# Attention and feed-forward layer on one core: eight places for e and signs, and the row sums behind the next sign

## The chip, the cores and the metric

The kernel runs on one core of one Trainium2 chip. The metric is the device time of one execution in microseconds (us); a comparison of kernels is made from several executions of each.

## The reference

One transformer layer over x of shape 4 x 1024 x 256, in float32. Attention has 16 heads of 128 and rotary embedding, and an unusual softmax over signed scores:

```python
scores = jnp.where(causal, q @ k.T / sqrt(128), 0)      # per head, 1024 x 1024
max_v = jnp.max(jnp.abs(scores), axis=-1, keepdims=True)
sgn = jnp.sign(scores)
attn_w = sgn * jnp.exp(sgn * scores - max_v)
attn = attn_w / (jnp.sum(jnp.abs(attn_w), axis=-1, keepdims=True) + 1e-06)
out = (attn @ v) @ W_O + b_O                            # summed over heads
```

Both halves of the layer stand behind a layer norm and are added to x. The second is a gated feed-forward part of width 704 with integer weights: `down(silu(gate(x)) * up(x))`.

## The kernel before

The kernel is written per engine: each engine has its own program, and semaphores join them. A batch is 1024 rows; the four batches run one after the other. Within a batch the 16 heads go in four iterations (`it`) of four heads, and a head goes in eight tiles of 128 queries. Tile i of a head has i + 1 blocks of 128 keys, so tiles grow from 128 to 1024 keys. All matrix products are done as three products of a high and a low part, so each operand is split in two: ScalarE copies the high part, VectorE or GpSimd subtracts it to get the low part.

The work is a pipeline over slots, one tile to a slot; 32 slots make an iteration, and the first five slots stand ahead of the loop, so that the loop body runs from slot 5 to slot 36. All engines run the same numbering, and each engine's `slot` function writes its own order. In slot s:

- TensorE (PE): transposes of the weights of tile s-1, scores of tile s+2, then in even slots the output projection of a pair of tiles (`project_out`, `zp<-wo,zt`), in odd slots the product of weights and values (`weigh_values`, `zp<-wt,v_sb`), then a projection for the next head into the bank `mb`: of q or k in positions 0, 2, 4, 5 of a head, of v in positions 6, 7.
- ScalarE (ACT): the high part of z (`z_high`), the exponentials of tile s (`exps`, L606), the row sums of tile s-2 (`sums`, L611: the absolute value is written over that tile's signs, and the sum is accumulated beside it and read out by an instruction of its own), the high part of the transposed weights of tile s-1 (`wt_high`), the signs of the scores of tile s+2 (`signs`, L600), and the high part of the rotated q or k (`qk_high`).
- GpSimd (POOL): the rotary sum (`rotate_add`, L1024), the low part of q or k (`qk_low`, L1029, which waits for `qk_high`), the small addition to a pair's row sums (`denominators`, L1041), exponentials times signs of tile s (`weights`, L1036), and the causal mask on the signs of tile s+2 (`mask_signs`, L1017).
- VectorE (DVE): the accumulation of the output (L826), product with the signs and row maximum of tile s+1 (`maxima`, L805, which waits for the masked signs), low part of z (`z_low`, L723), the two rotation products (L768, L770), the weight split in some slots (L789, L723), reciprocals (L816, which wait for `denominators`), the negated maximum (L811) and the low part of the transposed weights (L723).

The exponentials and the signs of a tile lie in a ring of `E_RING` places in `e_sb` and `sg`. A place is free again when the tile's row sums are done: `signs(tile)` waits for `sum_done`, which starts at `E_RING`. So with four places the signs of tile s+2 wait for the sums of tile s-2. The places differ in size, and `E_AT` works them out from the ring's length. `denominators` waits for the same semaphore, with `E_RING` in its number.

In the last iteration of a batch the next batch's projections are not made: none of v from slot 16 on, none of q or k from slot 24 on. After it comes the feed-forward part, which isn't touched by the change.

Of the kernel before, what the change touches and what calls it, by code (L numbers as in the profile page):

```python
# [33 lines left out]
SLOTS = ITER_HEADS * TILES  # L34
# [28 lines left out]


SCORE_RING, TP_RING, RAW_RING, VRAW_RING, GU_RING, ACC_RING, Y_RING = 2, 2, 3, 1, 2, 4, 1
WS_RING, E_RING = 2, 4

E_AT = [sum(P * (TILES - E_RING + 1 + r) for r in range(i)) for i in range(E_RING + 1)]

# [26 lines left out]
def pj_at(slot, last):  # L96


    if slot < 0 or slot % TILES not in PJ_SLOTS or (last and slot >= SLOTS - TILES):
        return None  # L100
    head, c = slot // TILES + 1, PJ_SLOTS.index(slot % TILES)
    return 4 * head + c, head, c


def vp_at(slot, last):

    if slot < 0 or slot % TILES not in VP_SLOTS or (last and slot >= SLOTS // 2):
        return None
    head = slot // TILES
    pair, unit = head // 2 + 1, 2 * (head % 2) + VP_SLOTS.index(slot % TILES)  # L110
    return 4 * pair + unit, pair, unit


def build(nc, x, w_attn, biases, bo, rope_cos, rope_sin, mask, w_gu, w_dn, s_gu, s_dn, ident, out):
    with ExitStack() as ctx:
# [149 lines left out]
        def e_tile(tile):  # L265

            at = E_AT[tile % E_RING]
            return e_sb[:, at:at + P * (tile % TILES + 1)]

        def sg_tile(tile):  # L270

            at = E_AT[tile % E_RING]
            return sg[:, at:at + P * (tile % TILES + 1)]
# [307 lines left out]
        def _(act):  # L581
# [5 lines left out]
            def qk_high(n, c, ring):  # L587
                act.wait_ge(rot_done, n + 1)
                copy(qk[:, ring, c % 2, 0, HALF * (c // 2):HALF * (c // 2 + 1)], swp[:, c % RAW_RING, :]).then_inc(qk_hi, 1)

            def v_high(n, ring, unit):
                act.wait_ge(vraw_ready, n + 1)
                copy(v_sb[:, ring, 0, 2 * unit:2 * unit + 2, :], vraw[:, :, :]).then_inc(v_hi, 1)

            def signs(tile, it):

                keys = P * (tile % TILES + 1)
                act.wait_ge(sum_done, it * SLOTS + tile + 1)
                act.wait_ge(score_ready, it * SLOTS + tile + 1)
                nc.scalar.activation(sg_tile(tile), sc[:, tile % 2, 0:keys], ACT.Sign).then_inc(sign_ready, 1)  # L600

            def exps(tile, it):

                act.wait_ge(negmax_ready, it * SLOTS + tile + 1 + SCORE_RING)
                e = e_tile(tile)
                nc.scalar.activation(e, e, ACT.Exp, bias=neg_max[:, tile % TILES:tile % TILES + 1]).then_inc(exp_ready, 1)  # L606

            def sums(tile, it):

                act.wait_ge(w_ready, it * SLOTS + tile + 1)  # L610
                nc.scalar.activation(sg_tile(tile), e_tile(tile), ACT.Abs,  # L611
                                     accum_out=row_sum[:, tile % 16:tile % 16 + 1]).then_inc(sum_done, 1)

            def z_high(pr, it):

                act.wait_ge(z_ready, it * ITER_PAIRS + pr + 1)
                copy(zt[:, pr % 2, 0, :], zp[:, 0:256]).then_inc(z_hi, 1)

            def wt_high(tile, it):

                i = tile % TILES
                for n, first, count in tile_chunks(tile):
                    at = first + 1 - i % 2
                    act.wait_ge(tp_ready, it * ITER_CHUNKS + n + 1)
                    copy(wt[:, tile // 2 % 2, 0, at:at + count, P * (i % 2):P * (i % 2 + 1)],
                         tp[:, n % TP_RING, 0:P * count].rearrange("p (j n) -> p j n", n=P)).then_inc(wt_hi, 1)

            def slot(s, it, last):

                vp = vp_at(s - 2, last)  # L630
                if vp:
                    n, pair, unit = vp
                    v_high(it * ITER_VP + n, pair % 2, unit)
                if s % 2 == 0 and s >= 4 and not (last and s - 4 >= SLOTS):
                    z_high((s - 4) // 2, it)
                if not (last and s >= SLOTS):
                    exps(s, it)
                if s >= 2 and not (last and s - 2 >= SLOTS):
                    sums(s - 2, it)
                if s >= 1 and not (last and s - 1 >= SLOTS):  # L640
                    wt_high(s - 1, it)
                if not (last and s + 2 >= SLOTS):
                    signs(s + 2, it)
                pj = pj_at(s - 3, last)
                if pj:
                    n, head, c = pj
                    qk_high(it * ITER_PJ + n, c, head % 2)
# [22 lines left out]
            with act.Fori(0, BATCH) as b:  # L670
# [9 lines left out]
                for s in range(FIRST_SLOT):  # L680
                    slot(s, b * ITERS, False)
                with act.Fori(0, ITERS - 1) as g:
                    for s in range(FIRST_SLOT, FIRST_SLOT + SLOTS):
                        slot(s, b * ITERS + g, False)
                for s in range(FIRST_SLOT, LAST_SLOT + 1):
                    slot(s, b * ITERS + ITERS - 1, True)
                    for n, at in enumerate(FW_SPLIT_SLOTS):
                        if s == at:
                            ffn_weights_high(n, b)
                    if s == SLOTS:  # L690
                        norm_root(b * 4 + 2, 0)
                    if s == SLOTS + 2:
                        norm_high(b * 2 + 1, range(0, 2), LN2_BANKS[0])
# [444 lines left out]
```

## Time and profile before

| what | value |
| --- | --- |
| three runs, median (lowest to highest) | 2373.08 us (2366.03 to 2375.72) |
| the profiled execution, its own time | 2375.33 us |
| its span, first to last instruction | 2373.4 us |
| mean granted clock of TensorE | 0.975 of full |
| busy: PE, DVE, ACT, POOL | 92%, 83%, 72%, 72% |
| DMA | 134.77 MB, mean 57 GB/s |

The span is what the trace covers; the execution's own time has the little that lies around it. A busy share is a mean over the whole span, with the steady part of attention, its ends and the feed-forward part in it.

### The profile page before, as it was taken

The page shows a single profiled execution, that of the slowest core. Times are in us where ns is not written, and L with a number is a line of the kernel's source. Part 1 is how long each engine was busy: PE and PEld are TensorE (multiplying, and loading weights), DVE is VectorE, ACT ScalarE, POOL GpSimd, SP SyncE. Part 2 cuts the span into 40 slices and gives each one's busy share as a digit, 9 for nine tenths or more (in the row PEclk, how much of TensorE's full clock was granted, in tenths as well). Part 3 has the DMA queues.
Part 4 walks back from the last instruction along what each step waited for, and adds up shares of the span by engine and source line. Part 5 has one row for each costly group of instructions (what it writes and reads, how often), then busy time and mean ns, then how long its engine had stood idle before and what let it go on. Part 6 is the DMA issues. An engine that isn't in the chain of part 4 may idle for free.

```text
span 2373.4 us, 50177 instructions
## 1 busy us (share of the span) xinstructions
PE 2189.9 (92%) x14352; PEld 1965.2 (83%) x14352; DVE 1966.4 (83%) x4936; ACT 1713.1 (72%) x3651; POOL 1707.0 (72%) x1849
## 2 busy tenths in 40 slices
PE   5999999988899999998989999999798999999978
PEld 4888888877688888887768888888787888888867
DVE  6888889985788888898479898889757889888974
ACT  3887878883488787888358787788745878788863
POOL 3888878872588888886268888788526888788842
PEclk8999999999899999999989999999898999999989
DMA  4222222221222221222022222222202222122221
GB/s 126 52 57 49 56 57 56 53 67 45 55 57 57 53 57 50 55 57 81 27 69 54 51 54 55 57 54 55 72 27 71 57 57 54 48 56 52 57 67 36
DMA packets 83770, 134.77 MB, mean 57 GB/s; under 512 B 11936, under 2 KB 29984, under 8 KB 83488
## 3 DMA queue, kind: packets, MB, share of 16 engines
q1 hardware_dynamic: 83488, 131.29, 20.9%
q8 instruction: 142, 2.33, 0.4%
q14 instruction: 140, 1.15, 0.2%
HBM read 59.94 MB, written 4.19 MB: 27 GB/s over the span
## 4 chain that ended last, share of the span: by engine, by line
PE 49%; issue 23%; DVE 14%; POOL 7%; ACT 5%; DMA 1%; DVEq 0%; ACTq 0%; POOLq 0%; SPq 0%
PE zp L383 17%; PE mb L383 15%; PE sc L383 10%; PE tp L442 6%; DVE e_sb L805 3%; DVE part L770 3%; POOL v_sb L1086 3%; DVE raw L768 2%; DVE wt L723 2%; ACT sg L600 2%; ACT e_sb L606 1%; POOL e_sb L1036 1%; POOL sg L1017 1%; DVE zt L723 1%; DVE acc L826 1%
## 5 line engine op out<-in xcount | busy, mean ns | idle before, releaser
L1036 POOL TENSOR_TENSOR e_sb<-e_sb,sg 128x128 f32<-128x128 f32 (+7 forms) x512 | 698.5, 1364 | 170.8 <-ACT e_sb L606 170.8
L383 PE MATMUL sc<-qk 128*128 128x512 f32 (+2 forms) x2304 | 558.1, 369 | 18.8 <-DVE neg_max L811 16.1
L383 PE MATMUL zp<-wt,v_sb 128*128 128x256 f32 x3840 | 516.6, 288 | 18.0 <-DVE acc L826 17.9
L383 PEld LDWEIGHTS zp<-wt,v_sb 128*128 128x128 f32 x3840 | 499.5, 196 | 31.7 <-issue 16.6
L805 DVE CUSTOM_DVE_ANT_0 e_sb<-sc,sg 128x128 f32<-128x128 f32 (+7 forms) x512 | 383.9, 750 | 96.9 <-POOL sg L1017 94.2
L383 PEld LDWEIGHTS sc<-qk 128*128 128x128 f32 x2304 | 379.1, 191 | 72.8 <-DVE neg_max L811 18.1
L723 DVE TENSOR_TENSOR wt<-tp,wt 128x512 fp32r<-128x512 f32 (+3 forms) x768 | 400.4, 548 | 42.5 <-ACT wt L583 35.3
L606 ACT ACTIVATE e_sb<-e_sb,neg_max 128x128 f32<-128x128 f32 (+7 forms) x512 | 397.4, 776 | 36.6 <-DVE neg_max L811 36.6
L583 ACT ACTIVATE wt<-tp 128x512 fp32r<-128x512 f32 (+3 forms) x768 | 347.3, 488 | 88.9 <-PE tp L442 83.6
L600 ACT ACTIVATE sg<-sc 128x128 bf16<-128x128 f32 (+7 forms) x512 | 334.1, 652 | 102.9 <-PE sc L383 102.1
L1024 POOL TENSOR_TENSOR swp<-swp,part 128x512 f32<-128x512 f32 x256 | 333.6, 1303 | 73.3 <-DMA swp<-raw 73.1
L1029 POOL TENSOR_TENSOR qk<-swp,qk 128x512 fp32r<-128x512 f32 x256 | 367.3, 1435 | 23.5 <-ACT qk L583 7.8
L383 PE MATMUL mb<-xt,wqkv 128*128 128x512 f32 x1440 | 378.5, 399 | 0.0
L442 PE MATMUL tp<-id_sb,e_sb 128*128 128x128 f32 x2304 | 341.4, 276 | 29.5 <-issue 13.7
L1017 POOL TENSOR_TENSOR sg<-sg,mask_sb 128x128 bf16<-128x128 bf16 x512 | 242.5, 474 | 163.9 <-ACT sg L600 162.3
L611 ACT ACTIVATE sg<-e_sb 128x128 bf16<-128x128 f32 (+7 forms) x512 | 346.7, 677 | 0.0
L442 PEld LDWEIGHTS tp<-id_sb,e_sb 128*128 128x128 f32 x2304 | 271.5, 141 | 67.3 <-issue 22.7
L383 PEld LDWEIGHTS mb<-xt,wqkv 128*128 128x128 f32 x1440 | 259.3, 192 | 43.4
L383 PE MATMUL zp<-wo,zt 128*128 128x256 f32 x1536 | 233.6, 288 | 54.8 <-DVE zt L723 54.6
L383 PEld LDWEIGHTS zp<-wo,zt 128*128 128x128 f32 x1536 | 204.8, 190 | 78.0 <-DVE zt L723 44.1
L583 ACT ACTIVATE zt<-zp 128x256 fp32r<-128x256 f32 x256 | 97.5, 381 | 199.3 <-PE zp L383 199.3
L826 DVE SCALAR_TENSOR_TENSOR acc<-zp,rinv,acc 128x256 f32<-128x256 f32 x512 | 222.3, 475 | 19.2 <-issue 13.4
(76 smaller groups left out, 2851.9 us busy)
## 6 DMA issues: line engine op xcount, KB each, us to landing
swp<-raw SPq DMA_DIRECT2D x512, 128.0 KB, 2.3
w_stage<-w_attn SPq DMA_DIRECT2D x136, 256.0 KB, 3.2
e_sb<-x SPq DMA_DIRECT2D x5, 1024.0 KB, 5.6
bias_sb<-biases SPq DMA_DIRECT2D x34, 130.0 KB, 2.2
acc<-x SPq DMA_DIRECT2D x4, 1024.0 KB, 5.7
out<-acc SPq DMA_DIRECT2D x8, 512.0 KB, 3.5
swp<-w_gu SPq DMA_DIRECT2D x8, 352.0 KB, 3.3
raw<-w_gu SPq DMA_DIRECT2D x8, 352.0 KB, 5.5
```

Source lines behind the costliest of these rows:

```text
L383: last = nc.tensor.matmul(dst, stat[a], mov[c], start=start and n == 0, stop=stop and n == 2, skip_group_check=not check)
L442: last = nc.tensor.transpose(tp[:, n % TP_RING, P * j:P * (j + 1)], e_tile(tile)[:, P * k:P * (k + 1)], id_sb[:, :])
L583: return nc.scalar.activation(dst, src, ACT.Copy)
L600: nc.scalar.activation(sg_tile(tile), sc[:, tile % 2, 0:keys], ACT.Sign).then_inc(sign_ready, 1)
L606: nc.scalar.activation(e, e, ACT.Exp, bias=neg_max[:, tile % TILES:tile % TILES + 1]).then_inc(exp_ready, 1)
L611: nc.scalar.activation(sg_tile(tile), e_tile(tile), ACT.Abs, accum_out=row_sum[:, tile % 16:tile % 16 + 1]).then_inc(sum_done, 1)
L723: return nc.vector.tensor_tensor(dst, whole, high.bitcast(F32), ALU.subtract)
L805: nc.vector.tensor_tensor_reduce(e_tile(tile), sc[:, tile % 2, 0:keys], sg_tile(tile), SCORE_SCALE, 0.0, ALU.mult, ALU.max, row_max[:, i:i ...
L1017: nc.gpsimd.tensor_tensor(diag, diag, mask_sb[:, :], ALU.mult).then_inc(sign_masked, 1)
L1024: nc.gpsimd.tensor_tensor(swp[:, ring, :], swp[:, ring, :], part[:, ring, :], ALU.add).then_inc(rot_done, 1)
L1029: nc.gpsimd.tensor_tensor(qk[:, ring, c % 2, 1, at], swp[:, c % RAW_RING, :], qk[:, ring, c % 2, 0, at].bitcast(F32), ALU.subtract).then_i ...
L1036: nc.gpsimd.tensor_tensor(e, e, sg_tile(tile), ALU.mult).then_inc(w_ready, 1)
```

## The change

The ring gets eight places, one for each tile of a head. In ScalarE's slot the row sums of tile s-2 move from in front of the high parts of the transposed weights to behind the signs of tile s+2. `E_AT` then gives tile i a place of i + 1 blocks, 36 blocks in all in place of 26.

```diff
-WS_RING, E_RING = 2, 4
+WS_RING, E_RING = 2, 8
...
                 if not (last and s >= SLOTS):
                     exps(s, it)
-                if s >= 2 and not (last and s - 2 >= SLOTS):
-                    sums(s - 2, it)
                 if s >= 1 and not (last and s - 1 >= SLOTS):
                     wt_high(s - 1, it)
                 if not (last and s + 2 >= SLOTS):
                     signs(s + 2, it)
+                if s >= 2 and not (last and s - 2 >= SLOTS):
+                    sums(s - 2, it)
                 pj = pj_at(s - 3, last)
                 if pj:
                     n, head, c = pj
```

The first place to look at is ScalarE in slot 11 (position 3 of the second head): the exponentials of tile 3 with 512 keys, the sums of tile 1 with 256, the signs of tile 5 with 768. Before:

```order
L606 ACTIVATE e_sb<-e_sb,neg_max 128x512
L611 ACTIVATE sg,row_sum<-e_sb 128x256
L624 REGISTER_ALU
L583 ACTIVATE wt<-tp 128x3x128
L600 ACTIVATE sg<-sc 128x768
L588 REGISTER_ALU
L583 ACTIVATE qk<-swp 128x512
```

Now:

```order
L606 ACTIVATE e_sb<-e_sb,neg_max 128x512
L624 REGISTER_ALU
L583 ACTIVATE wt<-tp 128x3x128
L600 ACTIVATE sg<-sc 128x768
L611 ACTIVATE sg,row_sum<-e_sb 128x256
L588 REGISTER_ALU
L583 ACTIVATE qk<-swp 128x512
```

The sums have gone from ahead of the copy of the transposed weights to between the signs and the high part of q or k.

The second place is ScalarE in slot 5 (position 5 of the first head), the first of the loop body, where the sums have 512 keys and the signs 1024. Before:

```order
L606 ACTIVATE e_sb<-e_sb,neg_max 128x768
L610 REGISTER_ALU
L611 ACTIVATE sg,row_sum<-e_sb 128x512
L624 ISA
L583 ACTIVATE wt<-tp 128x4x128
L624 REGISTER_ALU
L583 ACTIVATE wt<-tp 128x128
L600 ACTIVATE sg<-sc 128x1024
L588 ISA
L583 ACTIVATE qk<-swp 128x512
```

Now:

```order
L606 ACTIVATE e_sb<-e_sb,neg_max 128x768
L624 ISA
L583 ACTIVATE wt<-tp 128x4x128
L624 REGISTER_ALU
L583 ACTIVATE wt<-tp 128x128
L600 ACTIVATE sg<-sc 128x1024
L610 REGISTER_ALU
L611 ACTIVATE sg,row_sum<-e_sb 128x512
L588 ISA
L583 ACTIVATE qk<-swp 128x512
```

Here, too, the sums now stand between the signs and the high part of q or k. The work of TensorE, VectorE and GpSimd keeps its order. The third place is GpSimd in slot 13 (position 5 of the second head) and at the start of slot 14. Its queue reads so, with what each instruction waits for:

```order
L1024 TENSOR_TENSOR swp<-swp,part 128x512 [waits swap_in1,raw_ready]
L1036 TENSOR_TENSOR e_sb<-e_sb,sg 128x768 [waits exp_ready]
L1016 REGISTER_ALU
L1017 TENSOR_TENSOR sg<-sg,mask_sb 128x128 [waits sign_ready]
L1029 TENSOR_TENSOR qk<-swp,qk 128x512 [waits qk_hi]
L1041 TENSOR_TENSOR den<-row_sum,eps_sb 128x2 [waits sum_done]
L1036 TENSOR_TENSOR e_sb<-e_sb,sg 128x896 [waits exp_ready]
```

Nothing moved in it but a register instruction, which now stands ahead of the small addition (L1041).

## Rows read from the trace of the kernel before

**Rows 1.** The page: busy us (share of the span) and instructions of each engine.

```profile
PE 2189.9 (92%) x14352; PEld 1965.2 (83%) x14352; DVE 1966.4 (83%) x4936; ACT 1713.1 (72%) x3651; POOL 1707.0 (72%) x1849
```

**Rows 2.** Groups by line and shape: xcount | busy, mean ns | idle before <-releaser.

```profile
L383 PE MATMUL zp<-wo,zt 128*128 128x256 f32 x1536 | 233.6, 288 | 54.8 <-DVE zt L723 54.6
```

**Rows 3.** Timeline, head 1, positions 4 to 6: start, length, engine, operation [idle <-releaser].

```profile
804.13 0.87 DVE L826 SCALAR_TENSOR_TENSOR acc<-zp,rinv,acc 128x256 f32<-128x256 f32 x2
...
804.37 0.43 POOL L1017 TENSOR_TENSOR sg<-sg,mask_sb 128x128 bf16<-128x128 bf16 x1
...
804.99 1.09 DVE L805 CUSTOM_DVE_ANT_0 e_sb<-sc,sg 128x896 f32<-128x896 f32 x1
...
808.72 0.81 DVE L723 TENSOR_TENSOR wqkv<-w_stage,wqkv 128x512 fp32r<-128x512 f32 x1
...
809.08 1.61 POOL L1029 TENSOR_TENSOR qk<-swp,qk 128x512 fp32r<-128x512 f32 x1
...
812.38 0.86 PE L383 MATMUL mb<-wqkv,xt 128*128 128x256 f32 x5 [0.23 <-DVE part L770]
```

**Rows 4.** Timeline, head 1, positions 2 to 4, ScalarE and GpSimd.

```profile
797.89 0.42 ACT L611 ACTIVATE sg<-e_sb 128x256 bf16<-128x256 f32 x1
...
798.20 0.21 ACT L611 ACTIVATION_READ_ACCUMULATOR sg<-e_sb 128x1 f32 x1
...
800.17 0.81 ACT L600 ACTIVATE sg<-sc 128x768 bf16<-128x768 f32 x1 [0.62 <-PE sc L383]
...
800.88 0.62 ACT L583 ACTIVATE qk<-swp 128x512 fp32r<-128x512 f32 x1
...
801.58 1.29 POOL L1029 TENSOR_TENSOR qk<-swp,qk 128x512 fp32r<-128x512 f32 x1
```

**Rows 5.** Timeline, head 0, positions 4 to 6, around the loop's back edge.

```profile
770.45 0.42 DVE L723 TENSOR_TENSOR zt<-zp,zt 128x256 fp32r<-128x256 f32 x1
...
771.00 0.97 PE L383 MATMUL zp<-wo,zt 128*128 128x256 f32 x6 [0.65 <-DVE zt L723]
...
772.88 0.64 ACT L611 ACTIVATE sg<-e_sb 128x512 bf16<-128x512 f32 x1
...
774.78 0.76 PE L442 MATMUL tp<-id_sb,e_sb 128*128 128x128 f32 x5 [1.42 <-issue]
...
777.02 1.02 ACT L600 ACTIVATE sg<-sc 128x1024 bf16<-128x1024 f32 x1 [0.78 <-PE sc L383]
...
777.94 0.62 ACT L583 ACTIVATE qk<-swp 128x512 fp32r<-128x512 f32 x1
...
778.64 1.30 POOL L1029 TENSOR_TENSOR qk<-swp,qk 128x512 fp32r<-128x512 f32 x1
```

**Rows 6.** Timeline, head 2, position 5, GpSimd and VectorE.

```profile
835.23 0.88 POOL L1017 TENSOR_TENSOR sg<-sg,mask_sb 128x128 bf16<-128x128 bf16 x1
...
836.52 1.07 DVE L805 CUSTOM_DVE_ANT_0 e_sb<-sc,sg 128x896 f32<-128x896 f32 x1
```

**Rows 7.** Timeline, from head 0 to head 1, positions 7 to 2.

```profile
786.29 0.42 DVE L805 CUSTOM_DVE_ANT_0 e_sb<-sc,sg 128x256 f32<-128x256 f32 x1 [0.64 <-POOL sg L1017]
...
789.24 0.17 DVE L816 RECIPROCAL rinv<-den 128x2 f32<-128x2 f32 x1 [0.33 <-POOL den L1041]
...
795.35 0.38 ACT L583 ACTIVATE zt<-zp 128x256 fp32r<-128x256 f32 x1 [2.12 <-PE zp L383]
...
795.59 0.08 DVE L805 DVE_READ_ACCUMULATOR2_ANT row_max<- 128x1 f32 x1
...
795.76 0.42 DVE L723 TENSOR_TENSOR zt<-zp,zt 128x256 fp32r<-128x256 f32 x1
...
796.42 0.76 PE L383 MATMUL zp<-wo,zt 128*128 128x256 f32 x5
```

**Rows 8.** Timeline, last iteration of a batch, from head 2 to head 3.

```profile
510.25 0.17 DVE L816 RECIPROCAL rinv<-den 128x2 f32<-128x2 f32 x1 [1.71 <-POOL den L1041]
...
511.12 0.33 PE L442 MATMUL tp<-id_sb,e_sb 128*128 128x128 f32 x1 [1.47 <-DVE wt L723]
```

## The prediction

> **What bounds the kernel now.** I read the page's busy times first, then the groups of matmuls by shape, then the timeline of all engines over one head of each kind, since the change reorders one engine and averages can't show what that moves. TensorE (PE) is busy for 92% of the span [rows 1]. I call the place of a slot in its head, s modulo 8, its position. In the steady part PE stands still only twice a head. Once, at position 4, it waits for the low part of z; over the run the projections of z waited 54.8 us, nearly all of it for VectorE [rows 2]. Once it waits, 0.23 us, for VectorE to leave the bank mb [rows 3]. So PE sets the pace, but VectorE (DVE) is level with it over long stretches, and GpSimd (POOL) is level with DVE: a maximum (L805) starts 0.19 us after its mask (L1017) has ended, 804.37 + 0.43 = 804.80 against 804.99, which is also where DVE's accumulation ends, 804.13 + 0.87 = 805.00 [rows 3]. ScalarE (ACT) has idle time, yet what it feeds to POOL goes out with no reserve: `qk_low` on POOL starts 0.70 us after `qk_high` on ACT started, at both places shown (800.88 to 801.58, and 777.94 to 778.64) [rows 4, 5]. The reader should look for this: which ACT instructions feed an engine that is itself waiting.
>
> **What the change does on ACT, and what it costs.** No instruction of work is added or taken away. The larger ring (8 places) only makes it legal to take the next sign before the sum of two tiles earlier: the sum that a sign waits for is now that of tile s-6, done four slots before. POOL gets a register instruction ahead of the small addition of row sums; the addition stands behind an operation of 1.3 us or more [rows 5], which hides it, so I put it at nothing (uncovered it would be under 0.1 us a head). The wait of `denominators` is for sums that end one slot earlier, so it isn't new.
>
> The gain is what signs gain. The order was exponential, sum, transposed copies, sign, `qk_high`; it becomes exponential, copies, sign, sum, `qk_high`. But the sum was not in the way of the signs that others wait for: the sign of position 3 (tile 5, 768 keys) sat idle 0.62 us until PE's scores came, that of position 5 (1024 keys) 0.78 us [rows 4, 5]. The sum used to lie in that idle time. Other signs come 0.1 to 0.5 us earlier, in front of a POOL that is still busy. Gain: nothing.
>
> The loss is what the sum now holds up: everything behind the sign, first of all `qk_high`, and POOL's queue is in order behind `qk_low` (the mask of the next tile, the weights of the exponentials, the sum for the reciprocal). How long is a sum? For 256 keys from 797.89 to the end of its read-out at 798.20 + 0.21 = 798.41, 0.52 us, less the 0.10 us by which neighbours overlap (800.17 + 0.81 = 800.98 against 800.88): 0.42 [rows 4]. For 512 keys 0.64 of work and a like read-out, less two overlaps: 0.63 [rows 5].
>
> Term A, heads 1 and 3 of an iteration. At position 3 `qk_high` comes 0.42 later, so `qk_low` (801.58), the weights behind it and the mask at 804.37 do too, and the maximum starts at 805.41 in place of 804.99 [rows 3, 4]. DVE then runs without a gap to the second rotation product, for which PE already waits at 812.38 [rows 3]. One thing comes back: DVE's weight split at 808.72 (0.81 us) and POOL's `qk_low` at 809.08 (1.61 us, against 1.30 at 778.64) lie on each other and slow each other [rows 3, 5]; `qk_low` moves behind it, so POOL gets 0.31 back and DVE, I estimate, 0.1. PE loses 0.42 - 0.10 = 0.32. This needs projections in the head behind: heads 1 and 3 of three iterations and head 1 of the last, 7 a batch, 28 in all: 28 x 0.32 = 9.0 us. Bounds for one: 0 (nothing on this chain starts earlier, so no gain) and 0.42.
>
> In heads 0 and 2 the same 0.42 meets more slack: the mask ends at 835.23 + 0.88 = 836.11, and the maximum that needs it starts at 836.52 [rows 6], so 0.42 - (0.41 - 0.19) = 0.20 us reach DVE, which has other small gaps there; after the loop's back edge PE waits 1.42 us for instructions in any case [rows 5]. I take 0; the upper bound is 0.2.
>
> Term B, heads 0 and 2, from position 5 on. `qk_high` stands behind the sum of 512 keys: 778.64 becomes 779.27. From there POOL has no gap until the small addition for which DVE sits waiting 0.33 us at 789.24; the mask before it, too, has DVE waiting, 0.64 us [rows 7]. So DVE is 0.63 us late from 786.29, and from 789.24 without any gap up to the low part of z at 795.76. Two small reserves: DVE was free at 795.59 and waited for ACT's 795.35 + 0.38 = 795.73, so 0.17; and from the start of the low part to PE's matmul are 0.66 us (796.42) where a stalled PE needs 0.55 (770.45 to 771.00) [rows 5, 7], so 0.11. PE loses 0.63 - 0.17 - 0.11 = 0.35. Heads 0 and 2 of three iterations and head 0 of the last: 28 x 0.35 = 9.8 us. Bounds for one: 0 and 0.63. The same lateness behind heads 1 and 3 shrinks to 0.63 - 0.31 = 0.32, as much as PE is late there by term A, and there is no weight split at their end: nothing more.
>
> Term C, head 2 of the last iteration. Here no V projection covers POOL. DVE waits 1.71 us for the small addition and PE 1.47 us for DVE behind it [rows 8]; 0.63 later means 4 x 0.63 = 2.5 us. The end of attention, where ACT's table load for the square root comes one sum later but the copies one sum earlier, I estimate at 0.1 a batch, 0.4 in all, from -1 to +3.
>
> Sum: 9.0 + 9.8 + 2.5 + 0.4 = 21.7 us. The profiled execution took 2375.33 us (span 2373.4), 0.1% over the median of 2373.08, so 2397.0 by its own measure and 2394.8 by the median; I say 2394.
>
> A rule weighed against this. The Trainium skill ("Perfetto Trace Analysis", section "Identifying Performance Opportunities") says that improving a kernel generally means improving its most-contended engine, and takes TensorE's weight loads as the measure for that engine. They are busy 83% here, the page's figure agrees with PE being first, and by that rule a reordering on ACT, at 72%, would leave the time at 2373. I don't follow it, since the two places above join ACT to PE through POOL and DVE with slack of a tenth or two.
>
> **The rivals.**
> *No change* (chance 0.22, 2372 to 2380 us). The lateness is swallowed on its way: the signal from mask to maximum or from DVE to PE has more play than the rows show, or contention between POOL and DVE falls better. For it: all reserves are of 0.1 to 0.3 us, as large as my terms. Against: DVE and POOL have no gaps over these stretches. The Trainium skill's rule above leads here as well.
> *Faster* (0.07, about 2348 us). The mechanism is the one place where PE waits longest, position 4, behind the maximum of the 768-key tile, which waits for that tile's mask [rows 4]. If the sum did delay that sign, up to its 0.42 us in each of some 60 heads would come back, 25 us. It decides only if the copies in front of the sign, and not the scores, end last; the 0.62 us of waiting for PE speak against it.
> *Slower by more* (0.17, 2403 to 2415 us). The reserves don't add up, and A costs 0.42, B 0.63, the other heads 0.2: 28 x 1.25 = 35 us, with C 2408 to 2411. Also PE's longer stand in the last iteration may keep its clock low for longer.
> *My forecast* (0.54, 2385 to 2402 us).
> That the change does not do what it says can be left out: with eight places no sign waits for a sum that stands behind it.
>
> **How the numbers follow.** A measurement of this kernel tells about 0.5% from nothing, 2361 to 2385. Forecast and the larger loss lie above, 0.71, less some 0.02 at the edge; no change and a part of the edge 0.25; faster by over 0.5% 0.06. The range leaves out the upper tail of the larger loss and the faster case: 2370 to 2408.
>
> **What would show it.** ACT: a sum between each sign and `qk_high`. POOL: `qk_low` 0.4 late at position 4 and 0.6 late at position 6. DVE: the wait for the small addition at position 0 as long as before but all of it later. PE: a wait of about 0.5 us for DVE's rotation product in heads 1 and 3, and a new wait of about 0.3 for the low part of z at position 2 behind heads 0 and 2, some 28 of each. I am wrong if `qk_low` is late and PE doesn't wait, or if the waits for the mask at position 4 get shorter.

## The result: 1.2% slower

The changed kernel takes 2401.39 us (median of 4 runs, 2401.05 to 2401.45) against 2369.61 for the kernel before on the same chip: a ratio of 1.0124, 95% interval 1.0105 to 1.0143, some 29 us. The two medians by themselves lie 31.8 us apart; on four other chips the kernel before had medians of 2372.90 to 2373.96, nearer to what the ratio says. The profiled execution took 2401.37 us, its span is 2399.3. The forecast had 21.7 us. The page shows the same work done in more time, with VectorE 28 us busier than before though it has the same instructions, and in the chain of work that ended last GpSimd's share has grown from 7% to 20%, while TensorE's has fallen from 49% to 38%.

```profile
PE 2197.5 (92%) x14352; PEld 1962.1 (82%) x14352; DVE 1994.0 (83%) x4936; ACT 1717.9 (72%) x3651; POOL 1691.2 (70%) x1849
...
PE 38%; issue 22%; POOL 20%; DVE 12%; ACT 5%; DMA 2%; DVEq 0%; POOLq 0%; SPq 0%; ACTq 0%
```

The list of waits of the changed kernel (engine, line, who for, us in total, times, longest). Before, TensorE's wait for the low part of z was 54.6 us in 71 waits, for the rotation product 12.6 in 56, for `qk_low` 2.8 in 3, and GpSimd's for `qk_high` 7.8 in 11.

```profile
POOL qk L1029 <- ACT qk L583: 135.4, 185, 1.4
...
PE zp L383 <- DVE zt L723: 58.5, 96, 2.2
...
PE sc L383 <- POOL qk L1029: 16.8, 59, 1.1
```

GpSimd now waits for `qk_high` 185 times: the step that the forecast starts from. Of TensorE's waits, 25 are new for z, and 56 are new for `qk_low` itself, in front of the next head's first scores, where half of the old wait for the rotation product has gone.

**Where a head loses.** TensorE's projection of z at position 4 is a mark that every kernel has. The timeline of TensorE over heads 0 to 2 of the first batch, these lines alone, before:

```profile
60.47 0.97 PE L383 MATMUL zp<-wo,zt 128*128 128x256 f32 x6 [0.79 <-DVE zt L723]
...
90.84 0.98 PE L383 MATMUL zp<-wo,zt 128*128 128x256 f32 x6 [0.58 <-DVE zt L723]
...
121.57 0.98 PE L383 MATMUL zp<-wo,zt 128*128 128x256 f32 x6 [0.66 <-DVE zt L723]
```

and after, with position 2 of head 1 (84.80) between:

```profile
60.42 0.97 PE L383 MATMUL zp<-wo,zt 128*128 128x256 f32 x6 [0.78 <-DVE zt L723]
...
84.80 0.98 PE L383 MATMUL zp<-wo,zt 128*128 128x256 f32 x6 [0.41 <-DVE zt L723]
91.51 0.98 PE L383 MATMUL zp<-wo,zt 128*128 128x256 f32 x6 [0.59 <-DVE zt L723]
...
122.48 0.99 PE L383 MATMUL zp<-wo,zt 128*128 128x256 f32 x6 [0.66 <-DVE zt L723]
```

From head 0 to head 1 30.37 us became 31.09 (+0.72), from head 1 to head 2 30.73 became 30.97 (+0.24). Later in the batch the first kind grew by 0.8 mostly, the second by 0.24 to 0.28. Added up over all batches, the 28 stretches of each kind grew by 19.8 and by 7.0 us, where the forecast had 9.8 (term B) and 9.0 (term A).

**Head 1, positions 3 to 6, after** (answers to [rows 3, 4]; timeline of all engines):

```profile
807.37 0.41 ACT L611 ACTIVATE sg<-e_sb 128x256 bf16<-128x256 f32 x1
...
808.46 1.28 POOL L1029 TENSOR_TENSOR qk<-swp,qk 128x512 fp32r<-128x512 f32 x1 [0.49 <-ACT qk L583]
...
811.85 1.09 DVE L805 CUSTOM_DVE_ANT_0 e_sb<-sc,sg 128x896 f32<-128x896 f32 x1 [0.33 <-POOL sg L1017]
...
815.58 0.67 DVE L723 TENSOR_TENSOR wqkv<-w_stage,wqkv 128x512 fp32r<-128x512 f32 x1
...
816.17 1.29 POOL L1029 TENSOR_TENSOR qk<-swp,qk 128x512 fp32r<-128x512 f32 x1 [0.70 <-ACT qk L583]
...
817.59 0.62 PE L383 MATMUL sc<-qk 128*128 128x256 f32 x3 [0.26 <-POOL qk L1029]
...
819.10 1.70 PE L383 MATMUL mb<-wqkv,xt 128*128 128x256 f32 x12 [0.19 <-DVE part L770]
```

The sum stands ahead of `qk_high`, `qk_low` waits 0.49, and VectorE waits 0.33 for the mask where it had waited for nothing. The overlap of the weights' low part with `qk_low` is all but gone as forecast: 0.67 and 1.29 in place of 0.81 and 1.61. But TensorE loses its quarter microsecond at the scores already, which wait for `qk_low` directly.

**From head 0 to head 1, positions 0 to 2, after** ([rows 7]), once more all engines:

```profile
792.67 0.43 DVE L805 CUSTOM_DVE_ANT_0 e_sb<-sc,sg 128x256 f32<-128x256 f32 x1 [1.18 <-POOL sg L1017]
...
795.83 0.94 ACT L611 ACTIVATE sg<-e_sb 128x896 bf16<-128x896 f32 x1
...
797.47 1.30 POOL L1029 TENSOR_TENSOR qk<-swp,qk 128x512 fp32r<-128x512 f32 x1 [1.02 <-ACT qk L583]
...
798.20 1.11 DVE L723 TENSOR_TENSOR v_sb<-vraw,v_sb 128x512 fp32r<-128x512 f32 x1
...
802.82 0.98 PE L383 MATMUL zp<-wo,zt 128*128 128x256 f32 x6 [0.39 <-DVE zt L723]
```

and the same two instructions of GpSimd and VectorE before:

```profile
790.69 1.30 POOL L1029 TENSOR_TENSOR qk<-swp,qk 128x512 fp32r<-128x512 f32 x1
...
791.82 0.72 DVE L723 TENSOR_TENSOR v_sb<-vraw,v_sb 128x512 fp32r<-128x512 f32 x1
```

The maximum's wait grew from 0.64 to 1.18, so VectorE is 0.54 late from position 5's sum. And something that the forecast has nowhere: at position 0 the sum of 896 keys (0.94 us) holds up the head's last `qk_high`, `qk_low` waits 1.02 for it and comes to lie on VectorE's low part of V, which takes 1.11 in place of 0.72. By groups, the low parts of V (VectorE, same count; columns: busy us, mean ns, idle ahead) before and after:

```profile
L723 DVE TENSOR_TENSOR v_sb<-vraw,v_sb 128x512 fp32r<-128x512 f32 x128 | 125.0, 977 | 12.2 <-ACT v_sb L583 12.2
```

```profile
L723 DVE TENSOR_TENSOR v_sb<-vraw,v_sb 128x512 fp32r<-128x512 f32 x128 | 148.1, 1157 | 20.4 <-ACT v_sb L583 17.5
```

That is 23 of the 28 us by which VectorE is busier.

### The profile page after: what moved, and what is told of

Its sections match the earlier page's. It is cut to its first block, busy times and chain, and to the rows that moved or that the text cites. A ratio compares the mean times of both kernels' runs of the same rounds, so it can differ in the third digit from the quotient of the medians.

```text
span 2399.3 us, 50213 instructions
## 1 busy us (share of the span) xinstructions
PE 2197.5 (92%) x14352; PEld 1962.1 (82%) x14352; DVE 1994.0 (83%) x4936; ACT 1717.9 (72%) x3651; POOL 1691.2 (70%) x1849
## 4 chain that ended last, share of the span: by engine, by line
PE 38%; issue 22%; POOL 20%; DVE 12%; ACT 5%; DMA 2%; DVEq 0%; POOLq 0%; SPq 0%; ACTq 0%
PE zp L383 13%; PE mb L383 11%; PE sc L383 9%; POOL qk L1029 5%; PE tp L442 5%; POOL e_sb L1036 4%; ACT sg L600 4%; POOL sg L1017 4%; POOL swp L1024 3%; POOL v_sb L1086 3%; DVE e_sb L805 2%; DMA swp<-raw 2%; DVE part L770 1%; DVE raw L768 1%; DVE acc L826 1%
## 5 line engine op out<-in xcount | busy, mean ns | idle before, releaser
L1029 POOL TENSOR_TENSOR qk<-swp,qk 128x512 fp32r<-128x512 f32 x256 | 356.2, 1392 | 135.7 <-ACT qk L583 135.4
L383 PE MATMUL mb<-wqkv,xt 128*128 128x256 f32 x1440 | 197.6, 287 | 8.3 <-DVE part L770 5.4
```

The source lines that it names most:

```text
L383: last = nc.tensor.matmul(dst, stat[a], mov[c], start=start and n == 0, stop=stop and n == 2, skip_group_check=not check)
L1029: nc.gpsimd.tensor_tensor(qk[:, ring, c % 2, 1, at], swp[:, c % RAW_RING, :], qk[:, ring, c % 2, 0, at].bitcast(F32), ALU.subtract).then_i ...
```

## The experiments

Ratios are to the kernel before on the same chip, with their 95% interval. All kernels edit the changed one, in the slot of ScalarE unless said; "sum early" means that the row sum stands ahead of the transposed copies, as before the change.

### The ring alone, and the sum behind qk_high

In the first kernel the two lines of the sum are ahead of `wt_high` again; in the second they go down:

```
-                if s >= 2 and not (last and s - 2 >= SLOTS):
-                    sums(s - 2, it)
                 pj = pj_at(s - 3, last)
                 if pj:
                     n, head, c = pj
                     qk_high(it * ITER_PJ + n, c, head % 2)
+                if s >= 2 and not (last and s - 2 >= SLOTS):
+                    sums(s - 2, it)
```

> Eight places for e and the signs, ScalarE's order as before the change. Theory (the loss comes from qk_high standing behind the sum, and is carried to TensorE by GpSimd and VectorE): the larger ring costs nothing, ratio to before 0.998 to 1.002. Rival (the ring itself costs, by its longer waits on registers or by where e and the signs now lie): ratio up to 1.012, as the whole change.

> Eight places, the sum behind the sign and behind qk_high as well. Theory: qk_high is on time again, so GpSimd's low part of q or k starts 0.7 us after it as before the change and TensorE's new waits for it and for the low part of z at position 2 go; the sum now stands ahead of the next slot's v_high and z_high, which have 0.2 to 0.4 us of reserve less; ratio 1.000 to 1.004. Rival (what hurts is any sum behind the sign, since it delays the next exponentials and the high part of z too): ratio 1.009 or more.

Eight places with the old order: 2370.82 us, 1.0001 (0.9991 to 1.0011). The places and GpSimd's extra register instruction cost nothing. Sum behind the sign and behind `qk_high`: 2377.66 us, 1.0028 (1.0016 to 1.0041). So most of the loss is not the sum's place behind the sign but its place ahead of `qk_high`: 0.96 of the 1.24% go with that one exchange. In its profile GpSimd waits for `qk_high` 9 times and TensorE 71 times for the low part of z, as in the kernel before.

### One position undone at a time

The condition reads 5 in one kernel, 3 in another:

```
+                add = s >= 2 and not (last and s - 2 >= SLOTS)
+                early = s % TILES == 5
+                if add and early:
+                    sums(s - 2, it)
                 if s >= 1 and not (last and s - 1 >= SLOTS):
                     wt_high(s - 1, it)
                 if not (last and s + 2 >= SLOTS):
                     signs(s + 2, it)
-                if s >= 2 and not (last and s - 2 >= SLOTS):
+                if add and not early:
                     sums(s - 2, it)
```

> The change, but at position 3 of each head the sum (256 keys) stands ahead of the copies as before the change. Theory: only the 0.4 us of lateness at position 4 goes; heads 1 and 3 get back up to 0.24 us each (7 us in all), the larger loss at positions 6 to 2 stays: ratio 1.008 to 1.011. Rival (the two terms are one chain, and position 3 begins it): ratio below 1.004.

> The change, but at position 5 of each head the sum (512 keys) stands ahead of the copies as before the change. Theory: the 0.6 us of lateness at position 6 goes, and with it TensorE's waits for qk_low at position 6 (0.15 to 0.28 us in each head) and for the low part of z at position 2 behind heads 0 and 2 (0.41 us, 28 times); what is left is position 3, and the fourfold end of attention: ratio 1.002 to 1.006. Rival (the loss comes from the sums at positions 7 and 0, ahead of v_high): ratio 1.010 or more.

Position 3 undone: 2394.54 us, 1.0096 (1.0081 to 1.0111). From head 1 to head 2 it takes 30.73 us again (91.16 to 121.89), from head 0 to head 1 31.10: term A is what position 3 costs.

Position 5 undone: 2421.45 us, 1.0205 (1.0185 to 1.0225). That is slower than the whole change, where my theory had most of term B back. Its profile is of an execution of 2455.64 us at a mean granted clock of 0.967, so TensorE's stretches in it are longer where the clock fell. It shows in head 1, positions 5 and 6:

```profile
97.26 1.30 POOL L1033 TENSOR_TENSOR qk<-swp,qk 128x512 fp32r<-128x512 f32 x1
97.30 1.81 DVE L727 TENSOR_TENSOR wqkv<-w_stage,wqkv 128x512 fp32r<-128x512 f32 x1
...
100.64 0.98 PE L383 MATMUL zp<-wo,zt 128*128 128x256 f32 x6 [1.26 <-DVE zt L727]
```

An instruction of 0.67 us takes 1.81. In the kernel before it began 0.36 ahead of `qk_low` and took 0.81, and `qk_low` 1.61 [rows 3]. Here VectorE is still 0.4 late from position 3's sum (counted from the mark at position 4), while `qk_low`, no longer behind a sum, is on time, and begins 0.04 ahead of it. In 27 of the 28 heads with this instruction it takes 1.77 to 1.81. In one VectorE won the race all the same (the two recorded starts lie 0.03 apart), and there it is GpSimd that takes longer:

```profile
1308.78 1.86 POOL L1033 TENSOR_TENSOR qk<-swp,qk 128x512 fp32r<-128x512 f32 x1
1308.81 0.67 DVE L727 TENSOR_TENSOR wqkv<-w_stage,wqkv 128x512 fp32r<-128x512 f32 x1
```

From that head to the next 30.96 us pass, as with the whole change, and 32.10 to 33.70 from the other 27.

### Who comes first: the new theory, told in numbers

In the traces of the kernel before, of the changed one, of the one with position 5 undone and of the last one below I set each low part of V or of the weights that begins while an instruction of GpSimd runs against the time that this one still has. Where GpSimd's instruction isn't itself held up, the length is the rest of it plus 0.55 us (0.53 to 0.58; 61 cases for `qk_low` and 28 for the weights of the exponentials in the changed kernel alone): 1.26 + 0.55 = 1.81 here, 797.47 + 1.30 - 798.20 = 0.57, and 0.57 + 0.55 = 1.12 against 1.11 above. When VectorE is first it keeps its own length, and GpSimd's instruction grows by what VectorE has left, less some 0.15: `qk_low` takes 1.61 in place of 1.30 where 0.46 are left, 1.72 where 0.58 are left. The 0.81 of [rows 3] isn't the price of being first. That instruction of VectorE began at 808.72 in the last 0.26 us of GpSimd's mask, and 0.26 + 0.55 = 0.81:

```profile
808.55 0.43 POOL L1017 TENSOR_TENSOR sg<-sg,mask_sb 128x128 bf16<-128x128 bf16 x1 [0.90 <-ACT sg L600]
```

Low parts that read their whole value from PSUM (of z, of the transposed weights) take 0.41 and 0.68 whether GpSimd runs or not; in the changed kernel 180 of the former and 153 of the latter (of 512 keys) lie wholly inside an instruction of GpSimd.

So the two exclude each other, and the first one wins. The Trainium skill ("SBUF — State Buffer", section "Who interferes with whom") has this as a rule: VectorE and GpSimd share a pair of SBUF ports, and an instruction of VectorE with both inputs in SBUF contends with one of GpSimd that reads SBUF. The Trainium skill adds on the same page (section "SBUF: two separate sides") that whichever of them starts first gets the pair for the whole instruction. The traces agree: 1.81 against 0.67 for two inputs in SBUF, 0.41 in both cases for one. I call this the lock from here on. With it three more runs could be forecast:

> The row sum stands ahead of the copies again at positions 3 and 5, behind the sign at all others. Theory of the lock (VectorE's low part of the weights, read from SBUF twice, takes 0.68 us alone, 0.8 when it starts 0.34 ahead of GpSimd's qk_low, 1.81 when it starts 0.04 behind it; the run with only position 5 undone lost there because VectorE was 0.3 late from position 3 and GpSimd was not): with position 3 undone too VectorE is on time, the low part is back at 0.8, and from an odd head to the next 30.73 us pass as before; the wait of 0.4 at position 2 behind heads 0 and 2 stays, since the sum of 896 keys at position 0 still delays the last qk_high. Sum: 28 x 0.66 = 18.5 us, a ratio of 1.006 to 1.010. Rival (two sums that stand between the signs of positions 4 and 5 make ScalarE the bound there, lock or not): the loss of the odd heads stays, 1.016 or more.

> The row sum stands ahead of the copies again at position 0 alone. Theory: VectorE stays 0.54 us late from position 5 on, but GpSimd's qk_low of position 1 is early enough again that the low part of V takes 0.7 us in place of 1.09: the wait at position 2 shrinks from 0.41 to 0.1 or nothing, 8 to 11 us back from the 29 of the full change: 1.007 to 1.010. Rival (position 5 alone sets that wait, as the forecast had it): 1.011 to 1.014.

> The row sum stands ahead of the copies again at positions 0, 3 and 5. Theory: the wait at position 2 behind heads 0 and 2 has two feeders, the 0.54 us by which VectorE is late from position 5 on and GpSimd's qk_low at position 1, which waits for a qk_high behind the sum of 896 keys and then holds VectorE's low part of V for 0.4 to 0.7 us more. With both gone nothing is left: 1.000 to 1.003. Rival (the sums of positions 7 and 2 matter too, or ScalarE is the bound where two sums follow each other): 1.005 or more.

| sum early at | head 0 to 1, us | head 1 to 2, us | ratio (95%) |
|---|---|---|---|
| all positions (kernel before) | 30.37 | 30.73 | 1 |
| none (the change) | 31.09 | 30.97 | 1.0124 (1.0105 to 1.0143) |
| 3 | 31.10 | 30.73 | 1.0096 (1.0081 to 1.0111) |
| 5 | 31.03 | 33.70 | 1.0205 (1.0185 to 1.0225) |
| 3 and 5 | 31.04 | 30.71 | 1.0085 (1.0072 to 1.0098) |
| 0 | 30.84 | 30.99 | 1.0089 (1.0074 to 1.0104) |
| 0, 3 and 5 | 30.37 | 30.73 | 0.9999 (0.9990 to 1.0008) |

(The two middle columns are differences of starts, as above, from one profile each. In the row of position 5 alone some 1.55 of the 33.70 are a fall of the granted clock: other heads of that profile have 32.13.) All three came out as the theory of the lock had it. With 3 undone beside 5 VectorE is on time in head 1, and the low part of the weights is short again, though ScalarE has the same two sums in a row between two signs. All engines, head 1:

```profile
97.17 0.79 DVE L727 TENSOR_TENSOR wqkv<-w_stage,wqkv 128x512 fp32r<-128x512 f32 x1
97.50 1.61 POOL L1033 TENSOR_TENSOR qk<-swp,qk 128x512 fp32r<-128x512 f32 x1
```

0.37 us decide between 1.0085 and 1.0205: VectorE begins 0.33 ahead of `qk_low` here and 0.04 behind it there. In heads 0 and 2 either of two causes keeps the loss up. With position 5 undone VectorE reaches the low part of V sooner, at 79.66, but it then holds out until `qk_low` is through:

```profile
79.66 1.36 DVE L727 TENSOR_TENSOR v_sb<-vraw,v_sb 128x512 fp32r<-128x512 f32 x1 [0.19 <-ACT v_sb L583]
```

and TensorE stands 0.40 at position 2, as in the changed kernel. With position 0 undone the low part takes 0.82 (78.88), the wait at position 2 is gone, and 0.25 of the 0.72 us come back; what is left is VectorE's 0.54 from position 5. Only with both undone (and position 3 with them) is it 30.37 again. With 0, 3 and 5 undone the low parts of V take less than in the kernel before, without a gain in time, since VectorE waits elsewhere instead:

```profile
L727 DVE TENSOR_TENSOR v_sb<-vraw,v_sb 128x512 fp32r<-128x512 f32 x128 | 109.6, 856 | 23.6 <-ACT v_sb L583 23.6
```

### Moving VectorE's instruction instead

With position 5 undone, the low part of the weights of heads 1 and 3 goes behind the next maximum:

```
                 if not (last and s + 1 >= SLOTS):
                     maxima(s + 1, it)
+                held = w_split_at(s - 1) if s % 16 == 14 else None
+                if held:
+                    ...
+                    weights_low(it * ITER_WS + w_n, k % 2, chunk, w_n % WS_RING)
...
-                if ws:
+                if ws and s % 16 != 13:
                     weights_low(it * ITER_WS + w_n, k % 2, chunk, w_n % WS_RING)
```

> As the run with position 5 alone undone (1.0205), but VectorE makes the low part of the weights of position 5 (heads 1 and 3) behind the maximum of 1024 keys in place of ahead of it. Theory of the lock: it then starts when GpSimd's qk_low is nearly done and takes 0.7 to 0.9 us in place of 1.81, so 0.9 to 1.1 us go back to each of 28 heads: 1.007 to 1.012. Rival (ScalarE's two sums in a row are the bound, the long instruction on VectorE only fills a wait): no change, 1.018 or more.

2404.1 us, 1.0131 (1.0117 to 1.0146), over the band of the lock and below the rival's 1.018: 0.74%, 17 us, came back by moving one instruction of VectorE by one place, where 25 to 31 had been expected.

```profile
97.56 1.23 DVE L809 CUSTOM_DVE_ANT_0 e_sb<-sc,sg 128x1024 f32<-128x1024 f32 x1
...
98.71 0.69 DVE L727 TENSOR_TENSOR wqkv<-w_stage,wqkv 128x512 fp32r<-128x512 f32 x1
99.31 0.42 DVE L727 TENSOR_TENSOR zt<-zp,zt 128x256 fp32r<-128x256 f32 x1
```

The low part is at 0.69, but GpSimd has the small addition of row sums at its side, which now takes 0.75 in place of 0.20, and from head 1 to head 2 31.08 us pass, 0.35 over the kernel before.

### Three tries at a faster kernel, and a fourth

Every kernel keeps TensorE waiting about 0.6 us at position 4 for the low part of z, which stands on VectorE behind a maximum, and VectorE is idle 0.81 us ahead of that maximum. So the old order with this edit, the first half on ScalarE (the copy of z ahead of `qk_high` at the end of position 3's slot, no longer first at position 4), the second on VectorE (its low part ahead of the maximum, no longer behind it). The lines that leave out the old places are cut here:

```
+                if s % TILES == 3 and s >= 3 and not (last and s - 3 >= SLOTS):
+                    z_high((s - 3) // 2, it)
                 pj = pj_at(s - 3, last)
...
+                if projected_out and s % TILES == 4:
+                    z_low((s - 4) // 2, it)
                 if not (last and s + 1 >= SLOTS):
                     maxima(s + 1, it)
```

> The order of before (row sum ahead of the copies at every position, eight places kept) with one other edit: at position 4 of every head the fp32r copy of z goes ahead of qk_high on ScalarE, and its low part ahead of the maximum of 768 keys on VectorE. It takes up the wait that TensorE keeps at position 4 in every kernel so far (0.58 to 0.66 us for VectorE's low part of z, which stands behind a maximum of 0.96 us while VectorE was idle for 0.81 us ahead of that maximum). Theory: the low part of z moves into that idle time, the wait goes, qk_high is 0.38 late and has about that much slack at this position: 32 x 0.4 to 0.6 = 13 to 19 us, a ratio of 0.992 to 0.995. Rival (as in the change studied here, a qk_high that is 0.38 late holds GpSimd's queue and gives the gain back): 0.998 or more.

> As the run before, but only VectorE's half of the edit: the low part of z ahead of the maximum at position 4, ScalarE's order that of before. The copy of z ends at 89.6 where the maximum began at 89.5 in the profile of before, so VectorE starts the low part 0.1 later than the maximum started, and the maximum ends 0.4 to 0.5 later. Theory: TensorE's wait shrinks by 0.8, to nothing, but VectorE's chain behind it, which has only 0.25 us of idle time up to position 5, is 0.2 to 0.3 late: 0.994 to 0.998. Rival: VectorE's lateness comes out whole at the next wait, 0.999 or more.

> The edit of the first of these runs on the order in which the sum is ahead of the copies at positions 0, 3 and 5 and behind the sign elsewhere (that order alone: 0.9999). Theory: the same gain, 0.992 to 0.995, since the sum of position 4 is out of the way of the copies there. Rival: the sum behind the sign of position 6 meets the later chain, 0.998 or more.

All three missed, on the slow side: 2399.73 us, 1.0115 (1.0095 to 1.0135); VectorE's half alone 2434.4, 1.0255 (1.0238 to 1.0271); on the order with 0, 3 and 5 early 2408.3, 1.0145 (1.0125 to 1.0165). In the first one the wait at position 4 is gone, but the gain shows only behind the first head of a batch: 29.55 us from head 0 to head 1, 0.82 less. From heads 2, 6, 10 and 12 to the next it is 30.49 to 30.52, in one case 30.86: 0.1 more than before. TensorE now stands at the transposes right behind the projection, for GpSimd's weights of the exponentials, 28.9 us in 64 waits, one a head, where before it had 2.4 in 7:

```profile
PE tp L442 <- POOL e_sb L1044: 28.9, 64, 1.3
```

That fits the rival written beside the forecast: a `qk_high` that comes later holds GpSimd's queue and gives the gain back. And the odd heads lose 0.9 on top (31.65 from head 1), all engines:

```profile
87.80 0.87 PE L383 MATMUL zp<-wo,zt 128*128 128x256 f32 x6
...
94.14 1.30 POOL L1037 TENSOR_TENSOR qk<-swp,qk 128x512 fp32r<-128x512 f32 x1
...
94.47 1.52 DVE L729 TENSOR_TENSOR wqkv<-w_stage,wqkv 128x512 fp32r<-128x512 f32 x1
...
97.52 0.98 PE L383 MATMUL zp<-wo,zt 128*128 128x256 f32 x6 [1.26 <-DVE zt L729]
```

VectorE has lost the race once more, by 0.33 us: 94.14 + 1.30 - 94.47 = 0.97 are left of `qk_low`, and 0.97 + 0.55 = 1.52. The same instruction takes 1.50 in the other two. I had written the race down two experiments before and left it out of my own forecast. So a last kernel, the first of the three with the low part of the weights behind the maximum:

> The kernel with the copy and the low part of z first at position 4 (1.0115), and VectorE's low part of the weights at position 5 of heads 1 and 3 behind the maximum of 1024 keys. In the profile of the former, TensorE's wait at position 4 was gone and from heads 0 and 2 to the next 29.55 us passed in place of 30.37, but from heads 1 and 3 31.65 in place of 30.73, with the low part of the weights at 1.52 us 28 times, as GpSimd's qk_low began 0.33 ahead of it, and a wait of 1.26 for the low part of z two positions on. Theory of the lock: moved out of the overlap the low part costs 0.7 again, the heads 1 and 3 lose at most what is left, 0.1 to 0.4, and the gain of heads 0 and 2 shows: 28 x (0.1 to 0.4 - 0.82) = -20 to -12 us, a ratio of 0.990 to 0.996, faster than both kernels. Rival (the reordered maximum is what makes VectorE late at position 6, lock or not): 1.003 or more.

2447.86 us, 1.0315 (1.0293 to 1.0336): the slowest of all, and again a miss. Its forecast took the 29.55 of the first head for all even heads, so most of the gain that it counted on wasn't there (30.50 from head 2 to head 3 here too). The instruction got out of `qk_low`'s way and into that of the longer weights of the exponentials, by 0.06 us. GpSimd, VectorE and TensorE, head 1:

```profile
95.68 1.88 POOL L1049 TENSOR_TENSOR e_sb<-e_sb,sg 128x896 f32<-128x896 f32 x1
95.74 2.37 DVE L729 TENSOR_TENSOR wqkv<-w_stage,wqkv 128x512 fp32r<-128x512 f32 x1
...
98.50 0.98 PE L383 MATMUL zp<-wo,zt 128*128 128x256 f32 x6 [2.12 <-DVE zt L729]
...
99.82 2.90 PE L383 MATMUL mb<-wqkv,xt 128*128 128x256 f32 x12 [0.34 <-DVE part L776]
```

As a kernel it failed; as a measurement of the lock it is the cleanest: 95.68 + 1.88 - 95.74 = 1.82, and 1.82 + 0.55 = 2.37, for an instruction that I moved to shorten it. That the reordered maximum by itself makes VectorE late, the rival written there, isn't excluded by it: no kernel here has this order in heads 1 and 3 without a collision. No version that beats the kernel before was found.

## Why the prediction came out as it did

**The gain of the signs: nothing.** Held. The sign of position 3 (768 keys) still waits 0.62 for TensorE's scores, that of position 5 0.80, as in [rows 4, 5].

**The chain by which the loss travels.** Held, and shown by the second experiment: with the sum behind `qk_high` 0.28% is left of 1.24%. The Trainium skill's rule of the most-contended engine ("Perfetto Trace Analysis", section "Identifying Performance Opportunities"), which the prediction weighed and set aside, would have left 2373; the measurement stands against it in this kernel. The prediction read the measure of that page as agreeing with TensorE being first; TensorE's weight loads and VectorE are in fact level (1965.2 and 1966.4 us, [rows 1]).

**Term A, 0.32 a head, 9.0 us.** Measured 0.24 to 0.28, 7 us, and by undoing position 3 alone 0.28% or 7 us. The size is near, the last step is not: TensorE loses the time mostly in a wait of 0.26 for `qk_low` ahead of the next head's first scores, a semaphore of `scores` that I had not followed. So "a wait of about 0.5 for the rotation product" isn't there; it is 0.19, and half of them have gone.

**Term B, 0.35 a head, 9.8 us.** The step that failed. Measured 0.72 to 0.86 in most heads, 20 us in all. The 0.63 late `qk_low` at position 6 arrives as 0.54 at the maximum of 256 keys, as the prediction said, and there it stopped counting. Two things are missing. The sum of 896 keys at position 0 stands ahead of a `qk_high` too; I followed the sums of positions 3 and 5 alone. And VectorE's chain isn't made of constant durations: the later `qk_low` lands on the low part of V, +0.39 us. 0.54 + 0.39 less the two reserves that the prediction named, 0.17 and 0.11, is 0.65; the projection at position 2 is 0.62 later after its mark (84.80 - 60.42 against 84.23 - 60.47), and 0.1 more is lost up to position 4. The "0.1, I estimate" for the overlap in term A was near in size (0.81 became 0.67), but laid to the wrong neighbour: the mask ahead, and not `qk_low` behind, had made VectorE's instruction longer. With `qk_low` first the same pair costs VectorE 1.1.

"Nothing more" behind heads 1 and 3 held.

**Term C, 2.5 us.** From position 4 of head 2 to that of head 3 in a batch's last iteration: 29.13 us after, 28.55 with the ring alone, so 4 x 0.58 = 2.3. Against the profile of before it reads as a gain (30.04), because there the matmuls behind the wait of 1.47 [rows 8] ran at a lower clock:

```profile
512.59 3.74 PE L383 MATMUL zp<-wt,v_sb 128*128 128x256 f32 x17 [0.43 <-DVE acc L826]
```

that is 220 ns each, where 24 take 3.04 to 3.11 (130 ns) at the full clock. **The end of attention**, 0.4 forecast: against the ring alone the stretch from there to the feed-forward part is 30.54 - 28.68 = 1.86 us longer in the first batch. Up to the batch's last projection of z it is 0.8 to 2.5 longer in the four batches, 5.9 in all, of which 2.6 come back in what follows. Why it is more than the 0.1 a batch of the forecast, no run shows.

**The sum.** Both profiles, of the change and of the ring alone, have a mean granted clock of 0.979, and their executions lie 2401.37 - 2370.11 = 31.3 us apart. The 28 stretches of B make 19.7 of it, the 28 of A 7.2, the four of C 0.9 (one of them ran at the lower clock in the ring alone, else 2.3), the ends of attention 3.3, and 0.3 lie ahead of the first mark. Against the profile of before, with a mean clock of 0.975, only 26.0 are measured: the heads of A and B have grown by as much, 7.0 and 19.8, but C and the ends come out 0.9 shorter. In that profile the clock was lowered once in the middle of attention, too. The window from 310 to 315 us (length, busy time and instructions of PE, PEld, DVE, ACT, POOL, granted clock, DMA):

```profile
310.00:315.00 5.00, 3.63 (x12) 3.10 (x13) 4.04 (x9) 0.77 (x2) 2.31 (x2) 0.66 0.09 22
```

The ring alone has such a fall too, at 188 us, and the changed kernel none between 55 and 536 us; whether its new short waits have to do with that isn't shown by any run. So the total of 21.7 was short by a quarter to a third because B had half of its size and the ends of attention an eighth of theirs, and only the 1.8 us that A had too much stood against it. The measured time is 0.6 us inside the upper end of the forecast's band, 2402: the band held by little.

**The rivals.** "Slower by more" (2403 to 2415) had full A and full B; its sizes for B were nearer than mine, its reason, that the reserves don't add up, is half of it. "Faster" would have needed waits for the mask at position 4 to get shorter; VectorE's is 0.81 before and after.

## What to carry to other kernels

When an instruction is moved on one engine, list every instruction behind it that another engine waits for, at each position, not only at those where a wait shows now: here the position that gave back most when it alone was undone (0, with 0.35%) was one where nobody had been waiting for the copy. Then look at which pairs of VectorE and GpSimd instructions with operands in SBUF the shift brings together, and in what order they start: in this kernel VectorE first cost GpSimd 0.3 to 0.4, and GpSimd first made VectorE's instruction as long as what was left of GpSimd's plus 0.55. A lateness of one engine alone can be dearer than one of both: 1.0205 with VectorE late and `qk_low` on time, 1.0124 with both late.

## What the runs showed that I had not expected

- The lock's size: low parts of 0.67 us took 1.11, 1.36, 1.52, 1.81 and 2.37, each the rest of GpSimd's instruction plus 0.55; undoing half of a harmful change made it 0.8% worse.
- The weights' first copy (`wqkv<-w_stage`, SBUF to SBUF) does the same on a smaller scale: 0.41 alone, 0.62 where GpSimd's instruction has 0.33 us left, 1.38 where it has 1.10, so the rest of GpSimd's instruction plus 0.28.
- TensorE's clock after a stand: the 12 matmuls behind the waits at position 6 of head 1 took 1.70 us after 1.26 and 0.34 us in the first of the three tries, 2.41 after the same waits in the second, and 2.90 after 2.12 and 0.34 in the last kernel. From 100 to 103 us the granted clock is 0.50 in the second and in the last, the lower of its two levels, 1.2 GHz; in the first, after the same waits as in the second, it stays at the full 2.4. Its mean over the whole run is 0.961 in the last kernel.
